# Row maxima of attention scores: some pairs joined through a difference product and its positive part

## The edit

In some groups of four row tiles (two query tiles A and B, each with both halves of the keys), PE first makes for A and for B the difference of the two halves, as a product with the keys' second half plus a product with a negated copy of the first half, in one bank. ACT writes the positive part of the difference into SBUF (Relu), and PE makes the plain product with the first half. One DVE instruction adds that to the positive part and takes the maximum over the 512 sums, which is the maximum over both halves. Sixteen of the first unit's 32 tiles (rows 16 to 31) are treated so, with the differences in column banks, and four tiles in each of the seven later units, in one burst, with the differences in row banks. POOL makes the negated copies, and it now also makes the fp16 part of the experts' down weights, which ACT made before. The order of the first unit's tiles changes with it.

```diff
@@ -66,15 +66,19 @@
 CATCH_UP = 1
-WD_AT = (2, 5) + tuple(BURSTS * e + 4 for e in range(1, EXPERTS - 1))
+FIRST_ROWS = MAX_TILES // 4
+JOINED = tuple(range(2 * FIRST_ROWS, MAX_TILES, 4)) + tuple(MAX_TILES * u + 18 for u in range(1, UNITS))
+DIFFERENCE = {q + k: 2 * j + k for j, q in enumerate(JOINED) for k in range(2)}
+SUM_OF = {q + 2 + k: 2 * j + k for j, q in enumerate(JOINED) for k in range(2)}
+LEAD_DIFFERENCES = sum(n < MAX_TILES for n in DIFFERENCE)
+LEAST = -3.4028234e38
 BLOCK = 32
...
 EVEN_TURNED = 1 + TURN_ORDER.index(6)
-EARLY_ROWS = (2, 6, 10)
-FIRST_ROWS = MAX_TILES // IB
+EARLY_ROWS = (2, 6, 8)
 LATE_BURST, LATE_COL_BANK = 53, (4, 5)
@@ -252,6 +256,11 @@
         wait_cell = sb("wait_cell", [P, 4])
         kvsB = view(r3, 2048, KC * KVS, "p (c n) -> p c n", c=KC)
+        excess = [w2[k][:].bitcast(F32).rearrange("p (s f) n -> p s (f n)", s=2)[:, s] for k in range(2)
+                  for s in range(2)]
+        ks_negated = [w1[g // 2][:].rearrange("p c (h n) -> p c h n", h=PH)[:, g % 2] for g in range(GROUPS)]
         bank = [ctx.enter_context(nc.psum_tensor(f"bank{k}", [P, NB], F32)) for k in range(8)]
@@ -495,19 +504,36 @@
             u, r = divmod(n, MAX_TILES)
-            if u == 0:
-                jb, r = divmod(r, MAX_TILES // IB)
-                return u, (0, 2, 1, 3)[r % GH], r // GH, jb
-            p, jb = divmod(r, IB)
+            for first in (n - 3, n - 2, n - 1, n):
+                if first in JOINED:
+                    p, jb = first % MAX_TILES // IB + (n - first) % 2, 0
+                    break
+            else:
+                if u == 0:
+                    jb, p = divmod(r, FIRST_ROWS)
+                else:
+                    p, jb = divmod(r, IB)
             return u, (0, 2, 1, 3)[p % GH], p // GH, jb
...
             return slice(HALF * (hh // PH), HALF * (hh // PH + 1))
-        row_before, last_in = {}, {}
+        def reduced_by(n):
+            return sum(k not in DIFFERENCE for k in range(n + 1))
+        def wait_for_all_rows(pe):
+            pe.wait_ge(rows_max_done, reduced_by(UNITS * MAX_TILES - 1))
+            pe.wait_ge(excess_done, len(DIFFERENCE))
+        row_bank, row_before, last_in, in_ring = {}, {}, {}, 0
         for n in range(UNITS * MAX_TILES):
-            row_before[n], last_in[row_bank_of(n)] = last_in.get(row_bank_of(n)), n
+            if n in DIFFERENCE and n < MAX_TILES:
+                b = COL_BANK[DIFFERENCE[n] % len(COL_BANK)]
+            else:
+                b = ROW_BANK[in_ring % len(ROW_BANK)]
+                in_ring += 1
+            row_bank[n], row_before[n], last_in[b] = b, last_in.get(b), n
@@ -532,7 +558,7 @@
                 pe.wait_ge(*turn_before[turn])
             elif bank_of[turn] in LATE_COL_BANK:
-                pe.wait_ge(rows_max_done, UNITS * MAX_TILES)
+                wait_for_all_rows(pe)
@@ -805,8 +832,23 @@
                 .then_inc(x_bo_done, 1)
-            for split in split_d:
+            def negate_keys(g):
+                pool.wait_ge(k_loaded[g] if g else first_k_loaded, STACK_LOADED)
+                pool.tensor_scalar(ks_negated[g], ks[:, g, :, 0:NB], -1.0, 1.0, ALU.mult, ALU.mult)\
+                    .then_inc(k_negated, 1)
+            def down_weights(split):
+                pool.wait_ge(split.loaded, split.loaded_at)
+                pool.tensor_copy(split.parts[0], split.staged).then_inc(split.hi_done, 1)
                 lo_parts(split)
+            for e in range(2):
+                down_weights(split_d[e])
+            for g in range(GROUPS):
+                negate_keys(g)
+            for e in range(2, EXPERTS):
+                down_weights(split_d[e])
             for k in range(UNITS - 1):
                 scale_outputs(pool, k)
@@ -963,6 +1005,14 @@
+            def excess_of(n):
+                k = DIFFERENCE[n]
+                if k >= len(excess):
+                    act.wait_ge(rows_max_done, reduced_by({j: m for m, j in SUM_OF.items()}[k - len(excess)]))
+                act.wait_ge(rows_full, n + 1)
+                act.activation(excess[k % len(excess)], bank[row_bank[n]][:], ACT.Relu).then_inc(excess_done, 1)
             def maxima_to_rows(u):
@@ -982,6 +1032,9 @@
                     .then_inc(o_done, 1)
+            for n in range(MAX_TILES):
+                if n in DIFFERENCE:
+                    excess_of(n)
             maxima_to_rows(0)
             act.wait_ge(mT_done, 1)
@@ -989,8 +1042,6 @@
             for n in range(UNITS * BURSTS):
                 u, r = divmod(n, BURSTS)
-                if n in WD_AT:
-                    hi_part(split_d[WD_AT.index(n)])
                 if r == BURSTS - 2 and u + 1 < UNITS:
                     maxima_to_rows(u + 1)
@@ -1000,6 +1051,8 @@
                     act.activation(probs[:, tile % P_SLOTS, :], col_bank((exp_done, tile + 1))[:], ACT.Exp,
                                    scale=SCALE).then_inc(exp_done, 1)
+                    if n and hh % 2 and AHEAD + GH * (n + 1) in JOINED:
+                        excess_of(AHEAD + GH * (n + 1) + hh // 2)
                 if r == 0 and u:
                     out_of_unit(u - 1)
@@ -1208,31 +1261,54 @@
                     last.then_inc(v1_full, 1)
-            def row_tile(n):
-                u, hh, it, jb = row_of(n)
-                g, ib = divmod(u, IB)
-                it += HT * ib
+            def wait_for_row(n):
+                u = n // MAX_TILES
+                g = u // IB
                 if n == 0:
                     pe.wait_ge(first_k_loaded, STACK_LOADED)
...
                 if n == FIRST_ROWS:
                     pe.wait_ge(k_loaded[0], STACK_LOADED)
+                if n == JOINED[0]:
+                    pe.wait_ge(q1_lo_done, 4)
+                    pe.wait_ge(v1_done, 4)
+                if n in DIFFERENCE:
+                    pe.wait_ge(k_negated, g + 1)
                 if n == MAX_TILES:
                     pe.wait_ge(q_loaded[0], STACK_LOADED)
...
                     pe.wait_ge(k_loaded[g], STACK_LOADED)
-                if row_before[n] is not None:
-                    pe.wait_ge(rows_max_done, row_before[n] + 1)
+                if row_before[n] in DIFFERENCE:
+                    pe.wait_ge(excess_done, DIFFERENCE[row_before[n]] + 1)
+                elif row_before[n] is not None:
+                    pe.wait_ge(rows_max_done, reduced_by(row_before[n]))
+                elif n < 4:
+                    pe.wait_ge(*((q1_lo_done, 2) if n < 2 else (v1_done, 2)))
+            def row_product(n, keys, first, last):
+                u, hh, it, jb = row_of(n)
+                g, ib = divmod(u, IB)
+                rows, it = half_rows(hh), it + HT * ib
+                return pe.matmul(bank[row_bank[n]][:], qs[rows, g, hh % PH, it * P:(it + 1) * P],
+                                 keys[rows, hh % PH], start=first, stop=last)
+            def row_tile(n):
+                wait_for_row(n)
+                g, jb = n // MAX_TILES // IB, row_of(n)[3]
+                row_product(n, ks[:, g, :, jb * NB:(jb + 1) * NB], True, True).then_inc(rows_full, 1)
+            def difference(n, part):
+                g = n // MAX_TILES // IB
+                if part == 0:
+                    wait_for_row(n)
+                    row_product(n, ks[:, g, :, NB:TOKENS], True, False)
                 else:
-                    pe.wait_ge(*((q1_lo_done, 2) if n < 2 else (v1_done, 2)))
-                rows = half_rows(hh)
-                pe.matmul(bank[row_bank_of(n)][:], qs[rows, g, hh % PH, it * P:(it + 1) * P],
-                          ks[rows, g, hh % PH, jb * NB:(jb + 1) * NB],
-                          start=True, stop=True).then_inc(rows_full, 1)
+                    row_product(n, ks_negated[g], False, True).then_inc(rows_full, 1)
             transposes(NORM_FFN, 0)
@@ -1319,15 +1395,20 @@
                     last.then_inc(o1_full, 1)
-            for n in range(EARLY_ROWS[2], AHEAD):
-                if n == FIRST_ROWS:
-                    pe.wait_ge(q1_lo_done, 4)
-                    pe.wait_ge(v1_done, 4)
-                    pe.wait_ge(v_ones_done, 1)
+            for n in range(EARLY_ROWS[2], 2 * FIRST_ROWS):
+                row_tile(n)
+            for n in range(2 * FIRST_ROWS, MAX_TILES, 4):
+                for part in range(2):
+                    for k in range(2):
+                        difference(n + k, part)
+                for k in range(2, 4):
+                    row_tile(n + k)
+            for n in range(MAX_TILES, AHEAD):
                 row_tile(n)
                 if n == MAX_TILES + 5:
+                    pe.wait_ge(excess_done, LEAD_DIFFERENCES)
                     maxima(0)
+            pe.wait_ge(v_ones_done, 1)
             row = AHEAD
             for n in range(UNITS * BURSTS):
@@ -1335,11 +1416,18 @@
                 if r == BURSTS - 2 and u + 1 < UNITS:
                     maxima(u + 1)
+                joined = row in JOINED
                 for hh in range(GH):
                     column_tile(n, hh)
```

(28 more changed lines are left out.)

## The computation

```python
k = (latent @ Wk + bk).reshape(B, S, H, Dh)
v = (latent @ Wv + bv).reshape(B, S, H, Dh)
scores = jnp.einsum('bihd,bjhd->bhij', q, k) * SCALE
attn = jax.nn.softmax(scores, axis=-1)
out = jnp.einsum('bhij,bjhd->bihd', attn, v).reshape(B, S, D)
...
x = x + _L1_attn_ref(_layernorm(x, axis=-1), ...)
x = x + _L1_ffn_ref(_layernorm(x, axis=-1), ...)   # 8 experts: silu(x Wg) * (x Wu), then Wd
```

## Where the time went without the edit

| what | value |
|---|---|
| time, median of 3 runs | 494.08 us (492.57 to 512.67) |
| profiled execution, its own time | 492.37 us |
| its span on the slowest core (4) | 490.6 us (cores: 484.9 to 490.6) |
| busy, share of the span | PE 86%, DVE 71%, ACT 54%, POOL 32% |
| row maximum on DVE (L1653), 128x512 from PSUM | 256 times, mean 680 ns |
| DVE elementwise product of PSUM and SBUF, 128x512 f32 (L1722) | 32 times, mean 685 ns |
| exponential on ACT (L1001), 128x512 | 256 times, mean 606 ns |
| down weights, fp16 part on ACT (L829) | mean 652 ns |
| granted TensorE clock, 180 to 190 us / 190 to 200 us / after 200 us | 0.50 / 0.64 / 1.00 |
| DVE busy in 210 to 220 us / ACT / PE | 10.00 us / 8.78 us / 8.78 us |

### Profiler output for the unedited kernel

The page is one execution under the profiler, slowest core; times in us unless marked ns, Lnnn a source line. Parts: engine busy times, 40 slices in busy tenths (PEclk is TensorE's granted clock), DMA queues, the critical chain, the costliest instruction groups (busy, mean ns, idle before and its releaser), DMA issues.

```text
span 490.6 us, 6925 instructions; the slowest of 8 cores (484.9 to 490.6 us)
## 1 busy us (share of the span) xinstructions
PE 420.1 (86%) x2588; PEld 197.7 (40%) x2588; DVE 345.9 (71%) x675; ACT 264.7 (54%) x470; POOL 154.6 (32%) x156
## 2 busy tenths in 40 slices
PE   1696789967577897989899898898888999999997
PEld 1356638446333211212122122123254665566656
DVE  5853657547686898999999999986475873344435
ACT  2674174536354205888988988997824423322240
POOL 2997728980414000100000000054032223222330
PEclk9998979979558755999999999999999999999999
DMA  7993000001001243000000000000000000000002
GB/s 207 261 273 82 0 1 2 0 0 44 1 0 33 53 99 75 2 25 23 1 24 3 23 24 0 24 2 2 1 0 1 1 0 1 0 3 1 0 1 86
DMA packets 16595, 16.92 MB, mean 34 GB/s; under 512 B 2865, under 2 KB 15026, under 8 KB 16562
## 3 DMA queue, kind: packets, MB, share of 16 engines
q1 hardware_dynamic: 16394, 16.37, 12.3%
q10 hardware_dynamic: 168, 0.11, 0.1%
HBM read 12.16 MB, written 1.05 MB: 27 GB/s over the span
## 4 chain that ended last, share of the span: by engine, by line
DVE 37%; PE 35%; ACT 7%; DMA 6%; POOL 5%; SPq 4%; issue 4%; ACTq 0%; DVEq 0%; POOLq 0%
DVE row_max L1653 26%; PE bank L1059 25%; DMA q_stack<-in_L_ffn_Wu_dram 4%; ACT r L1001 4%; SPq L565 3%; DVE r L1450 2%; PE bank L1307 2%; DVE r L1571 2%; PE bank L1295 1%; PE bank L1233 1%; PE bank L1317 1%; POOL k_stack L767 1%; PE bank L1073 1%; POOL rstd L727 1%; POOL x_tok L762 1%
## 5 line engine op out<-in xcount | busy, mean ns | idle before, releaser
L1653 DVE TENSOR_REDUCE row_max<-bank 128x1 f32<-128x512 f32 x256 | 154.7, 680 | 3.8 <-PE bank L1233 3.8
L1001 ACT ACTIVATE r<-bank 128x512 f32<-128x512 f32 x256 | 131.3, 606 | 18.6 <-PE bank L1295 18.5
L1233 PE MATMUL bank<-k_stack,q_stack 64*128 64x512 f16 x256 | 89.4, 421 | 4.7 <-issue 2.4
L1295 PE MATMUL bank<-q_stack,k_stack 64*128 64x512 f16 x256 | 75.4, 389 | 16.5 <-ACT r L1001 7.2
L1307 PE MATMUL bank<-r 128*32 128x512 f32 x512 | 69.1, 612 | 2.3 <-ACT r L1001 1.3
L820 POOL TENSOR_TENSOR r<-r 128x512 f16<-128x512 f32 x32 | 37.5, 1174 | 77.3 <-ACT r L1021 77.3
L1014 ACT ACTIVATE r<-bank 128x512 f32<-128x512 f32 x32 | 19.0, 597 | 75.7 <-PE bank L1059 75.6
L1295 PEld LDWEIGHTS bank<-q_stack,k_stack 64*128 64x128 f16 x256 | 18.1, 94 | 92.9 <-ACT r L1001 74.9
L1722 DVE TENSOR_TENSOR r<-r,bank 128x512 f32<-128x512 f32 x32 | 21.8, 685 | 44.8 <-PE bank L1059 43.5
L1059 PE MATMUL bank<-xT,wg_hi 128*128 128x512 f16 x128 | 43.3, 379 | 1.4 <-DVE xT L1470 1.1
L1059 PE MATMUL bank<-xT,wu_hi 128*128 128x512 f16 x128 | 43.3, 379 | 0.0
(11 more groups left out here) (224 smaller groups left out, 706.3 us busy)
## 6 DMA issues: line engine op xcount, KB each, us to landing
k_stack<-in_L_ffn_Wg_dram SPq DMA_DIRECT2D x1, 2048.0 KB, 12.6
q_stack<-in_L_ffn_Wu_dram SPq DMA_DIRECT2D x1, 2048.0 KB, 21.4
q_stack<-r SPq DMA_DIRECT2D x18, 64.0 KB, 2.3
k_stack<-r SPq DMA_DIRECT2D x18, 64.0 KB, 2.2
x_tok<-in_L_attn_x_dram SPq DMA_DIRECT2D x4, 256.0 KB, 4.1
wd_hi<-in_L_attn_w_dram SPq DMA_DIRECT2D x1, 1024.0 KB, 10.8
wd_lo<-in_L_attn_w_dram SPq DMA_DIRECT2D x1, 1024.0 KB, 13.4
r<-in_L_ffn_Wd_dram SPq DMA_DIRECT2D x4, 256.0 KB, 2.8
```

The costliest lines, as they stand in the source:

```text
L1001: act.activation(probs[:, tile % P_SLOTS, :], col_bank((exp_done, tile + 1))[:], ACT.Exp, scale=SCALE).then_inc(exp_done, 1)
L1233: pe.matmul(bank[row_bank_of(n)][:], qs[rows, g, hh % PH, it * P:(it + 1) * P], ks[rows, g, hh % PH, jb * NB:(jb + 1) * NB], start=True, s ...
L1295: pe.matmul(col_bank((exp_done, tile + 1))[:], ks[rows, g, hh % PH, jt * P:(jt + 1) * P], qs[rows, g, hh % PH, ib * NB:(ib + 1) * NB], sta ...
L1653: dve.tensor_reduce(row_max[:, u % 2, it, hh, jb:jb + 1], bank[row_bank_of(n)][:], AX_X, ALU.max)\
```

## Timing with the edit

The kernel now needs 0.77% more time.

The changed kernel took 499.09 us (median of 7 runs; before, measured beside it, 494.61 us). The ratio to the kernel before is 1.0077, 95% interval 1.0055 to 1.0099: it is slower by 0.8%. The ratio leaves out three runs (518.93 and 523.13 us, and 512.67 us of the kernel before) in which cores of one die ran at a lower granted clock. The profiled execution took 499.09 us, with spans of 490.5 to 497.4 us on the cores.

What follows compares the result with a forecast made beforehand. The prediction took DVE to bound the lead, and DVE plus an equally long second limit to bound the bursts; 4.2 us (lead) + 2.8 us (bursts) = 7.0 us off 494.1 gave 487.1 us, range 482.5 to 492.0.

Steps and rivals of the forecast that it cites:

- The lead, 4.2 us: First unit, bound by DVE: 16 maxima become 8 joined instructions, saving 4.8 us, less 0.6 us for filling the chain.
- A second limit of 2.39 us for a burst: Bursts: the fourth column tile waits for the first exponential's bank, taking 2.39 us, as long as four maxima on DVE.
- 0.4 us gained in a unit: Seven later units: expected net gain of 0.4 us each from joining tiles in one burst, 2.8 us in all.
- the 0.8 us a unit: Bursts: only what PE waits for DVE can go, 3.6 us in 90 us, 0.8 us per unit.
- 0.445 us each: Joined burst: ACT takes two positive parts at 0.445 us, paid for in the unit by the moved rounding.
- 0.3 us for the added products: Joined burst: gets about 0.3 us longer by the products added on PE.
- A table load at each Relu: Joined bursts: four ACT table loads in each of seven cost about 36 us, time near 523 us; held unlikely.

Runs made afterwards that it cites:

- the four later runs with this lead: Changed kernel with joined tiles in first unit only (487.51 us), without DVE's wait in the bursts (492.27), with Relu of 8 columns there (491.01), with both (489.10).
- three variants: Changed kernel with joined tiles in the first unit only (487.51 us), without DVE's wait in the bursts (492.27 us), or with Relu of 8 columns there (491.01 us).
- the kernel with the short row maxima: The kernel before, with DVE reducing only 64 of 512 columns from row tile 42 on; 487.95 us (one execution).
- both cuts: Changed kernel; in the seven joined bursts DVE reduces the plain product without waiting and Relu takes 8 of 512 columns; 489.10 us (one execution).

## Review

### Why the prediction was wrong

The forecast was 487.1 us (482.5 to 492.0), from 4.2 us gained in the lead and 2.8 us in the bursts; measured were 499.09 us. The main cause is what the joined instruction has to wait for in the seven bursts with joined tiles: two differences on PE, and positive parts that ACT makes behind its exponentials. This stops two engines in each unit (8 bursts, one of them joined).

DVE stands idle 2.44 us in a joined burst (1.68 and 0.77 us in the one shown) to save 1.2 us of work, and has no spare time later to win it back. About half of that is the order on PE, which makes both differences before the plain product that DVE needs: with the wait for the positive parts taken out DVE is still idle 1.25 us there. (No run changed that order.) The rest is the positive parts, which come later still. So DVE comes late with the unit's combined maxima, where the chain that ended last has 1.01 us more than at the plain pace of 2.39 us a burst. PE waits for the row bank that ACT's second Relu frees, and around the joined burst the chain has 1.11 us more.

A unit takes 21.24 us instead of 19.87, the bursts 170.7 us instead of 163.3. With DVE's wait alone taken out the unit takes 20.42 us, with wait and Relu both cut 20.09 us; with the joined tiles of the bursts undone 19.87 us, and the kernel 0.57% less than the one before.

- **The lead, 4.2 us: right within 0.4 us.** Sixteen maxima became eight joined instructions 0.61 us apart; the forecast gave each the 0.598 us of a maximum. The stretch from first row maximum to combined maximum went from 22.18 to 18.33 us, and to 17.7 us in the four later runs with this lead. PE's six products and ACT's two Relus for each four tiles kept DVE fed: the eight follow each other without a gap. The first column tile came only 2.5 us earlier in this pair of traces, as the lead also began 1.6 us later.
- **A second limit of 2.39 us for a burst, set by PE and ACT, beside the four maxima of DVE that take as long: right, on a row that didn't show it.** The forecast read it off a burst of the kernel before (315.20 to 317.59 us) that it took to lie after the last row tile. PE still made row tiles there, and DVE reduced without a gap until 323.05 us, so that both limits were at work. The run with DVE reducing 64 of 512 columns does show it: idle 52.4 of 90 us, and a unit of the kernel before still took 19.77 us, 0.10 less.
- **0.4 us gained in a unit (2.8 us in the bursts): wrong, it lost 1.37 us (7.4 us). This is the step that failed.** The forecast took the 0.8 us a unit for which PE waits on DVE as what can go. With DVE nearly idle PE's waits for ACT rise from 4.8 to 9.8 us in 90 us, so most of that wait only covered waits for ACT, and a unit gains 0.10 us. And the forecast counted the positive parts as ACT time alone, 0.445 us each, paid for by the rounding moved to POOL. It put the wait for them at nothing and didn't ask when they are ready. They stand in ACT's order behind the first and the second pair of exponentials, the DVE instruction needs them and a plain product that PE makes behind both differences, and only four banks of row tiles lie between PE and DVE. So the time saved in the joined burst became idle time of DVE there, and more.
- **0.3 us for the added products: not contradicted, not isolated.** With DVE's wait out and the Relu cut to 8 columns a unit took 20.09 us, 0.22 us above the kernel before and 0.32 us above the one with DVE nearly idle. The two short Relus are still in it, and so are 1.26 us in which DVE has no product to reduce.
- **The Relu's own place on ACT.** Without DVE's wait the unit still took 20.42 us: the second full Relu holds the bank that PE needs for the next burst's row tile. Cutting it as well saved 0.33 us. The wait and the Relu cover each other; either cut alone gives 0.82 or 0.84 us, both together 1.15 us, and not their sum.
- **A table load at each Relu, named as the strongest way to end slower: didn't happen.** The only load around the bursts on core 4 is one of 1.28 us ahead of the first exponential, as before. The Trainium skill, "ScalarE: Activation LUTs", section "Table sets: the hidden batching unit", says that cheap functions, relu among them, are in every set; the trace agrees, with no load at any of the 14 Relus between exponentials. That the kernel might end slower was thus named, with the wrong mechanism.

Of the miss of 12.0 us, 2.8 + 7.4 = 10.2 us lie in the bursts and 4.2 - 2.5 = 1.7 us at the first column tile. Most of the 1.7 us is the later begin of the lead, in an execution whose granted clock stood at 0.81 for most of the time up to there, and that of the kernel before at no time; with the same program up to the bursts and without that level, three variants reached the first column tile 2.5 to 4.9 us sooner than the changed kernel.

### What to carry to other kernels

An engine at 100% busy isn't the only limit when another loop has the same length: compare the saving with the next limit's period before counting it, here 4 x 0.598 us of DVE against 2.39 us of PE and ACT. To see the next limit, take away nearly all work of the busiest engine and look at what period is left. When work moves from a full engine to one with some idle time, cost its place in that engine's order and not only its length: here an instruction that saved 0.6 us waited 1.68 us, for a product behind two others on PE and a positive part behind two exponentials on ACT. The same rewrite paid where the helping engine was idle (the lead, 3.85 us) and cost where it was in the loop (7.4 us).

### What the runs showed of the hardware

The granted TensorE clock has a level between half and full. Windows of 100 to 120 us (busy us of PE, PEld, DVE, ACT and POOL with counts, then clock, DMA share, GB/s), the changed kernel on core 4, then the kernel with the short row maxima on cores 3 and 4:

```profile
100.00:120.00 20.00, 19.44 (x126) 13.55 (x124) 12.29 (x18) 13.10 (x21) 10.85 (x8) 0.81 0.00 1
```

```profile
100.00:120.00 20.00, 15.53 (x113) 13.03 (x114) 12.08 (x20) 9.91 (x15) 7.46 (x5) 0.86 0.10 27
100.00:120.00 20.00, 20.00 (x128) 13.81 (x126) 11.68 (x17) 13.31 (x21) 11.51 (x9) 0.81 0.00 1
```

A mean of 0.81 can be a mixture of 1.2 and 2.4 GHz, as the 0.86 of core 3 is; but the clock records behind the 0.81 windows hold one stretch at 0.8125 of full speed (on core 4 of the changed kernel from 68.0 to 122.6 us). All eight cores of the changed kernel's profiled execution had it for most of the time up to the bursts, and none in the profile of the kernel before; with the short row maxima cores 4 and 5 had it for 116 and 112 us and the other six had not; with both cuts it was cores 2 and 3. Three variants that share the changed kernel's program up to the bursts ran without it on all cores, so the change is probably not its cause. That isn't shown, however: in all seven runs of the changed kernel no core had a mean clock above 0.912, against 0.923 to 0.940 in the profile of the kernel before, and the clock of the runs of that kernel beside them is not known.

From 210 to 350 us every window of core 4 has 1.00 in both kernels, so the comparison of the bursts is free of it; the later begin of the lead (first row maximum at 156.4 us against 154.8 us) is not. The three variants without the level had their first column tile at 176.8 to 179.2 us and the changed kernel at 181.7, 2.5 to 4.9 us later. As an estimate from these, the changed kernel without the level would lie between 2.0 us above and 0.4 us below the kernel before, instead of 4.5 us above, if the latter ran without it. It may not have: it took 494.61 us beside the changed kernel and 491.32 us beside the experiments. So the 7.4 us lost in the bursts are firm, and the 0.8% of the whole is less so.

The Trainium skill, "TensorE: Matmul & The Clock Gate", section "Part 1: The HAM clock gate (the "warmup" mystery)", describes a peak-current limiter that takes a whole die to 13/16 of the clock once three cores of it run dense matmuls. The level agrees, 13/16 is 0.81; the whole die doesn't, since cores 6 and 7 of the same die ran without it beside cores 4 and 5.

A Relu between exponentials costs about as much as one more exponential (0.48 us from 233.05 to 233.53 us). The sum with maximum in one DVE instruction, with its accumulator read of 80 to 90 ns, is as dear as a plain maximum of the same size (0.61 against 0.60 us from one to the next).
